# Large aggregations: when VectorE takes a tile's sums out of PSUM

**Profiler page.** One profiled execution on the slowest core, in us unless ns is written; L12 is line 12 of the kernel. 1 busy time (PEld: TensorE's weight loads), 2 busy tenths in 40 slices (PEclk: granted clock), 3 DMA queues, 4 the chain that ended last, 5 costly groups with the idle time before them and its releaser, 6 DMA issues. The chain is left out here.

```text
span 9404.5 us, 75233 instructions
## 1 busy us (share of the span) xinstructions
PE 4346.5 (46%) x13451; PEld 2600.3 (28%) x13452; DVE 4508.4 (48%) x9271; ACT 1112.7 (12%) x2124; POOL 5110.1 (54%) x5299
## 2 busy tenths in 40 slices
PE   0112244444455522178663225555544543288880
PEld 0112012111222211167553112222222212166660
DVE  7765465566655558645434844444444334011112
ACT  0101000000000001133221110000000001133330
POOL 0025765666777765377776557777777773300004
PEclk9656666677777765589886557777777775699995
DMA  1043333343444464322223634444444456200003
GB/s 36 0 165 113 103 91 81 92 130 102 111 111 113 113 117 100 115 57 50 34 38 69 177 96 125 136 123 136 123 120 126 129 101 218 72 27 27 27 27 113
DMA packets 531044, 903.91 MB, mean 96 GB/s; under 512 B 202924, under 2 KB 368452, under 8 KB 523608
## 3 DMA queue, kind: packets, MB, share of 16 engines
q0 software_dynamic: 235808, 574.34, 25.1%
q1 hardware_dynamic: 227208, 182.68, 6.7%
q10 hardware_dynamic: 67872, 145.33, 4.4%
HBM read 700.14 MB, written 208.21 MB: 97 GB/s over the span
## 5 line engine op out<-in xcount | busy, mean ns | idle before, releaser
L889 POOL DMA_INDIRECT agg_ring<-table,agg_idx x4320 | 4160.5, 963 | 1618.7 <-issue 1301.6
L1088 PE MATMUL agg_sums<-agg_weighted,all_ident 128*128 x4144 | 2028.7, 654 | 2155.5 <-DVE agg_weighted L1006 2155.5
L1088 PEld LDWEIGHTS agg_sums<-agg_weighted,all_ident 128*128 128x128 f32 x4144 | 866.8, 212 | 3336.0 <-issue 3336.0
L1006 DVE TENSOR_TENSOR agg_weighted<-agg_ring,agg_prob x518 | 1155.7, 2283 | 215.7 <-ACT agg_prob L1127 139.5
L2222 POOL DMA_INDIRECT combine_y<-ye,combine_pos x100 | 94.5, 945 | 1158.9 <-DVE combine_pos L2230 1131.5
L1378 PE MATMUL agg_hp<-agg_xt,agg_w 128*128 128x256 f32 x1600 | 432.4, 432 | 443.2 <-ACT agg_ht L1348 329.1
L1067 DVE TENSOR_TENSOR agg_acc<-agg_acc,agg_sums 128x256 f32<-128x256 f32 x196 | 82.5, 421 | 942.2 <-PE agg_sums L1088 938.9
L2135 PE MATMUL experts_hp<-all_w,experts_xt 128*128 x1696 | 508.0, 452 | 0.6 <-ACT experts_xt L2162 0.6
L1378 PEld LDWEIGHTS agg_hp<-agg_xt,agg_w 128*128 128x128 f32 x1600 | 349.9, 221 | 513.9 <-ACT agg_ht L1348 340.8
L2183 DVE COPY experts_ysb<-experts_yp 128x256 f32<-128x256 f32 x105 | 44.6, 425 | 894.7 <-PE experts_yp L2154 894.7
L1392 PE MATMUL agg_yp<-agg_w,agg_ht 128*128 128x256 f32 x1600 | 359.5, 381 | 3.7
(11 more groups left out here) (411 smaller groups left out, 6177.5 us busy)
## 6 DMA issues: line engine op xcount, KB each, us to landing
agg_ring<-table,agg_idx POOLq DMA_INDIRECT x4320, 2.8
y<-agg_ysb ACTq DMA_DIRECT2D x25, 1024.0 KB, 4.1
rank_y<-y SPq DMA_DIRECT2D x10, 2560.0 KB, 12.2
rank_x<-x SPq DMA_DIRECT2D x30, 640.0 KB, 6.8
copies<-first_sort_words SPq DMA_DIRECT2D x16, 1024.0 KB, 23.8
copies<-last_sort_words ACTq DMA_DIRECT2D x16, 1024.0 KB, 29.0
experts_x<-xe SPq DMA_DIRECT2D x106, 128.0 KB, 2.1
xe<-rank_z ACTq DMA_DIRECT2D x15, 896.0 KB, 15.4
```

The lines of the kernel that those rows point to most:

```text
L889: pool.indirect_dma_start(out=self.ring[:, at:at + self.RW], out_offset=None, in_=self.table, in_offset=bass.IndirectOffsetOnAxis(ap=self. ...
L1006: return dve.tensor_tensor(weighted[:, ds(buf, UC)].rearrange("p (j h c) -> p j h c", j=UNIT, h=H), ring[:, ds(st.at(at_u), UNIT * RW)].re ...
L1088: mm = pe.matmul(sums[:, :], S["ident"][:, :], weighted[:, ds(buf + j * 2 * CW, 2 * CW)], start=False, stop=False, skip_group_check=True)
```

**Timings so far.**

- median of 3 runs: 9407.36 us (9403.33 to 9409.35)
- the profiled execution: its time, its span: 9406.29 us, 9404.5 us
- mean granted TensorE clock: 0.731 of full
- VectorE busy over the span: 4508.4 us (48%)
- GpSimd busy over the span: 5110.1 us (54%)
- ring gathers (L889), all three aggregations: 4320 of 963 ns; 1301.6 us idle before them put down to issue
- first large aggregation: about 980 to 3230 us of the span
- other large aggregation: about 5600 to 7770 us of the span

**Task.**

```python
e = e_left[src] + e_right[dst]                      # one value per edge and head
e = jnp.where(e >= 0, e, NEG_SLOPE * e)
e_max = segment_max(e, dst, num_segments=N)
e_exp = jnp.exp(e - e_max[dst])
denom = segment_sum(e_exp, dst, num_segments=N)
alpha = e_exp / (denom[dst] + EPS)
out = segment_sum(Wh[src] * alpha[:, :, None], dst, num_segments=N)   # Wh[src]: 256 wide
```

**Change tried.** The two additions of TensorE's sums to `acc` no longer follow the chunk's own weighing. They stand in two places: in the next chunk, between its scores and the wait for its exponentials (where for a tile's first chunk they add leftovers, which the factor for the old maximum then turns to zero), and at the tile's end, now behind the tile's share of the sort. `acc` and `den` are no longer cleared for each tile. TensorE begins a chunk's products after the additions inside that same chunk. ScalarE's share of the sort also moves ahead of the store of the tile. Loops of several tiles keep their order, without a share inside.

```diff
-    TS = 4 if self_loop else 5
-    CS = 10
+    TS = 2 if self_loop else 3
+    CS = 11
...
-                dve.wait_ge(const, 2)
+                dve.memset(acc[:, :], 0.0).then_inc(const, 1)
+                dve.memset(den[:, :], 0.0).then_inc(const, 1)
+                dve.wait_ge(const, 4)
...
-                def tile(t):
+                def tile(t, share=None):
...
-                    dve.memset(acc[:, :], 0.0).then_inc(tstep, 1)
-                    dve.memset(den[:, :], 0.0).then_inc(tstep, 1)
...
                         dve.tensor_copy(m[:, :], mn[:, :]).then_inc(cstep, 1)
+                        if not (isinstance(t, int) and t == 0):
+                            dve.wait_ge(finished, t * 2)
+                        dve.wait_ge(used, u0 + kk + WB)
+                        for j in range(2):
+                            dve.tensor_tensor(acc[:, :], acc[:, :], sums[:, j * CW:(j + 1) * CW], ALU.add).then_inc(combined, 1)
+                            dve.wait_ge(combined, kk * 2 + (j + 1))
                         dve.wait_ge(probs, kk + 1)
...
-                        dve.tensor_tensor(den[:, :], den[:, :], dsum[:, :], ALU.add).then_inc(combined, 1)
-                        dve.wait_ge(used, n + (WB + 1))
-                        for j in range(2):
-                            dve.tensor_tensor(acc[:, :], acc[:, :], sums[:, j * CW:(j + 1) * CW], ALU.add).then_inc(combined, 1)
-                            dve.wait_ge(combined, kk * 3 + (j + 3))
+                        dve.tensor_tensor(den[:, :], den[:, :], dsum[:, :], ALU.add).then_inc(cstep, 1)
+                        dve.wait_ge(cstep, c + 11)
+                    if share:
+                        share()
+                    dve.wait_ge(used, ((c0 + nk * ng) >> 3) + (k0 + nk) + WB)
+                    dve.sem_inc(st.dve_passed, 1)
+                    for j in range(2):
+                        dve.tensor_tensor(acc[:, :], acc[:, :], sums[:, j * CW:(j + 1) * CW], ALU.add).then_inc(finished, 1)
+                        dve.wait_ge(finished, t * 2 + (j + 1))
...
                 for i, (first, n) in enumerate(segs):
-                    over(dve, first, n, tile)
-                    beside.vector(dve, i)
+                    if n == 1:
+                        tile(first, lambda: beside.vector(dve, i))
+                    else:
+                        over(dve, first, n, tile)
+                        beside.vector(dve, i)
...
             def _(pe):
                 pe.wait_ge(const, 2)
+                pe.matmul(sums[:, :], S["ident"][:, :], zeros[:, :], start=True, stop=True, skip_group_check=True).then_inc(begun, 1)
...
-                        pe.wait_ge(combined, kk * 3 + 1)
+                        pe.wait_ge(combined, kk * 2 + 2)
```

More of the change, by code:

```diff
@@ L979, in aggregate @@
         combined, inverted, tile_done, out_stored = s.sem("combined"), s.sem("inverted"), s.sem("tile_done"), s.sem("out_stored")
+        begun, finished = s.sem("begun"), s.sem("finished")
         beside.allocate(s)
@@ L995, in _ @@
                 beside.begin_vector(dve)
-                dve.wait_ge(const, 2)
+                dve.memset(acc[:, :], 0.0).then_inc(const, 1)
+                dve.memset(den[:, :], 0.0).then_inc(const, 1)
+                dve.wait_ge(const, 4)
                 dve.sem_inc(taken, cfg.RU)
                 dve.sem_inc(used, WB)
-                dve.sem_inc(combined, 1)
                 dve.sem_inc(tile_done, 1)
+                dve.wait_ge(begun, 1)
                 dve.wait_ge(st.info_in, 16)
@@ L1129, in tile @@
                         act.activation(score[:, 0:SW], negs[:, :], ACT.Copy).then_inc(blank, 1)
+                    if share:
+                        share()
                     store(t)
                 for i, (first, n) in enumerate(segs):
-                    over(act, first, n, tile)
-                    beside.scalar(nc, act, i)
+                    if n == 1:
+                        tile(first, lambda: beside.scalar(nc, act, i))
+                    else:
+                        over(act, first, n, tile)
+                        beside.scalar(nc, act, i)
                 act.wait_ge(out_stored, NT * 16)
```

**Effect.** New time over old: 0.9853, so faster.

The kernel takes 9270.02 us (9266.14 to 9273.85), beside 9408.36 us of the kernel before in the same comparison: ratio 0.9853, 95% interval 0.9841 to 0.9866. That is 138 us less.

A forecast was written before the change was run, and what follows sets the result against it. The prediction took GpSimd's 220 us standstill in the first large aggregation as the bound (floor 9187 us). Terms of 70, 60 and 33 us summed to 163 us: 9407 - 163 = 9244 us, range 9188 to 9310.

The forecast's parts named there:

- the gain is bounded by GpSimd's standstill: First large aggregation: a stage can win only the time GpSimd's gathers stand still for VectorE, together 220 us.
- the other large aggregation gains nothing: There VectorE already waits 410.2 us for gathered rows; the change only lengthens that wait, gain put at zero.
- the additions in the next chunk and the memsets cost nothing: Two extra additions fall into the wait for the exponentials and two memsets go: no cost.
- The first stretch: First large aggregation, 970 to 1500 us: ten tiles at 9.4 us cover 80.7 us of standstill; 70 us taken.
- From 2000 us on: First large aggregation, last 28 tiles: 39 us of standstill left, some 5 us saved per tile; 33 us taken.
- The middle stretch: First large aggregation, 1500 to 2000 us: nine tiles save at most 85 of 100.4 us; 60 us taken.
- The other side: Nearly every share opens with a turn, 98 tiles take 0.3 us more: 9437 us; chance of slower 0.03.

**Why the prediction was nearly right, and which term of it was off.**

The prediction was 163 us less, 9244 us; measured were 138 us less, 9270.02 us. The main cause of the 138 us: VectorE no longer stands idle at each tile's end until TensorE has done the tile's last products; it does the tile's share of the sort in that time, frees the ring sooner, and GpSimd's stream of gathers stands still for 80.5 us instead of 227.0 us in the first large aggregation. With the share put back behind the additions and all else kept, the kernel took 9395.79 us where the kernel before took 9397.03 us.

- **That the gain is bounded by GpSimd's standstill, not by VectorE's wait: right.** VectorE's wait for the sums fell by 428.6 us, but the stage by 145.3 us. 184.3 us of it became a wait for gathered rows, which costs nothing, since the next gather comes every 1.25 us in the median (0.95 us and 0.30 us of issue) whether VectorE is early or not.
- **That the other large aggregation gains nothing: right.** Its time from first to last gather went from 2169.1 to 2173.4 us; in the six traces of this case it lies between 2167.4 and 2173.4 us. It has no VectorE share to put into the gap, and VectorE already waited for rows there.
- **That the additions in the next chunk and the memsets cost nothing: right within what the runs can tell.** The additions take 0.87 us in a wait of 1.5 us for the exponentials, of which 0.73 us is left after them. With the share put back and these kept, the time was that of before within 0.1%.
- **A cost that the prediction did not have.** With the share first, VectorE sits idle longer ahead of a tile's first operation without waiting for anything that the profile shows: 2.7 us instead of 1.8 us on average in tiles 1 to 16, and 88.5 us instead of 50.4 us over the stage. With the share put back it was 49.5 us. Why is open, and no run prices it.
- **The first stretch, up to 1500 us, ten tiles, predicted at 70 us: right.** The standstill there went from 80.7 to 11.4 us, 69 us.
- **From 2000 us on, predicted at 33 us: nearly right, in part by luck.** Up to 3300 us, 39.0 us became 7.4 us, 32 us. But the stage ran on to 3421.6 us in the kernel before, with 7.0 us more of standstill that the prediction left out, so 38 us were won. And "7.5 us and less" for the shares of the second sort was misread from one tile: until 2600 us tiles of 7.5 to 7.7 us take turns with tiles of 10.1 to 10.3 us, so that more than 5 us a tile could be hidden. The term did not hang on it, since there was no more standstill to win.
- **The middle stretch, 1500 to 2000 us, predicted at 60 us: this term was mis-sized.** It went from 100.4 to 61.8 us, 39 us. (The stage runs ahead in the kernel after; over the same gathers, numbers 341 to 646, it is 100.4 to 62.3 us, so the shift does not make the miss.) The step was "part of the wait comes back inside the share": I named the mechanism, turns that stand on TensorE behind the tile's last products, but took it at 25 us of 85. A turn is a step of the sort in which TensorE transposes the words that VectorE compares next. In this stretch turns stand in the shares of tiles 10 to 16, and VectorE's waits for turned words in these tiles rose from 17.6 to 61.4 us. So 44 us came back, and not 25. Before, from 1511.4 to 1873.1 us:

```profile
DVE next_sort_words L183 <- ACT next_sort_words L230: 9.6, 4, 2.7
DVE next_sort_words L189 <- ACT next_sort_words L232: 8.0, 4, 2.7
```

  and after, from 1439.4 to 1782 us:

```profile
DVE next_sort_words L189 <- ACT next_sort_words L232: 33.4, 4, 11.3
DVE next_sort_words L183 <- ACT next_sort_words L230: 28.0, 4, 11.3
```

  A tile that opens with a turn waits up to 11.3 us, which is all that it had won. With the same 175 steps cut so that a turn stands late in its share, the waits for turned words of the whole stage fell from 82.7 to 21.3 us, GpSimd's standstill from 80.5 to 19.4 us, and the kernel took 9203.94 us, ratio 0.9794, where the change as it was made has 0.9853. The cut list was there to read: with equal cuts, three of the twelve shares from tile 5 on open with a turn or a turn back, and seven more reach one after one to five compare steps of about 1.4 us, before the 9.4 us are over.
- **The other side, nearly every share opening with a turn and 98 tiles at 0.3 us more: did not happen.** Three shares of the first sort open so, and the additions and TensorE's later start cost nothing measurable.

The terms came to 163 us. GpSimd's standstill fell by 146.5 us: 22 us less than predicted in the middle, 5 us more at the end. Two things that no term had took some 8 us of it back: the stage starts nearly 4 us later, and the other large aggregation took 4.3 us longer, of which no run shows the cause. That is the 138 us of the kernel.

**What to carry to other kernels.**

When work is moved into a wait, ask which engines that work needs: the part of it that needs the engine one waits for stands in the same queue and brings the wait back. Order the moved work so that what needs only the idle engine comes first; here that choice alone was worth some 55 us more. And price such a move by the standstill of the stream that feeds the stage, not by the wait that goes away: 429 us of wait removed gave 145 us of time. When the standstill is small already, look at how evenly the moved work is dealt out: with the change in place, the first sort over 25 tiles instead of 17 gave 9190.97 us, beside some 9259 us; in the kernel before, the same spread gave only 20 us.

**What the runs showed of the hardware that was not expected.**

- **Clearing two small tiles moved the start of the stage.** The memsets of `acc` and `den` now stand ahead of the release of the ring, and behind some 6 us of memsets for the sorts whose completion VectorE now has to have seen before it. The last rows of VectorE before the stage's first gather, kernel after:

```profile
979.99 1.76 DVE L290 MEMSET last_sort_words<- 128x2048 int32 x1 [0.38 <-issue]
981.76 0.27 DVE L291 MEMSET last_sort_zeros<- 16x256 int32 x1
982.04 0.27 DVE L997 MEMSET agg_acc<- 128x256 f32 x1
982.26 0.07 DVE L998 MEMSET agg_den<- 128x8 f32 x1
```

  GpSimd's first gather then starts at 983.35 us instead of 979.48 us, though VectorE began the stage 0.9 us earlier. In the kernel before, what GpSimd waited for last there was its indices; now it is VectorE's release. It is nearly 4 us that the change gave away.
- **The pace of the gathers did not depend on how hard the ring was driven.** In the kernel with the first sort over 25 tiles GpSimd stands still for 6.8 us in 2226.9 us, and one gather still takes 946 ns in the median, as in the kernel before with its 227.0 us of standstill. Not all gathers are so short: in each of the six traces the longest of this stage takes 2.7 to 3.9 us, against 1.2 us in the other large aggregation. What stretches them is not shown. The Trainium skill, in "Perfetto Trace Analysis", section "DMA Instruction — SWDGE (GPSIMD)", says that such a record ends when the descriptors are written, not when the data have moved; the rows agree, with 2.8 us in the median from issue to landing beside 0.95 us for the record.
